# A four-layer vision tower: an expert's first products moved into the preceding stage, two recurrence products moved to another engine, and dummy products in a softmax

## The chip, the cores and the metric

The kernel runs on all eight cores of one Trainium2 chip. Each core computes 4 of the 32 images, by the same program and without talking to the others. The metric is the device time of the slowest core in microseconds (us); every time below is in us unless marked ns. TensorE is the matrix engine, VectorE the elementwise engine, ScalarE the engine of activation functions, GpSimd a fourth one; the profile calls them PE, DVE, ACT and POOL, and the weight loads of the matrix engine PEld.

## What is computed

A token stage is followed by four layers of attention and experts, each as `h = h + f(layernorm(h))`, in float32, on 37 tokens of 256 numbers for each image. The pieces that matter here:

```python
# layer 0 attention, 16 heads of 16: a decaying sum over the tokens
upd = (1.0 - k)[..., :, None] * v[..., None, :]
_, kv = associative_scan(combine, (k[..., :, None], upd), axis=1)
h = einsum('nthd,nthde->nthe', q, kv) @ out_w.T + out_b
# layer 2 experts begin with an attention of 16 heads of 16
attn = softmax(einsum('bqhd,bkhd->bhqk', q, k) / sqrt(16), axis=-1)
# layer 3 attention: a gated sum over the tokens
state = state * exp(g_t) + v_t * k_t;  out_t = einsum('bhvk,bhk->bhv', state, q_t)
# layer 3 experts: 8 experts with 128 slots each
logits = einsum('bnd,esd->bnes', xn, sn)          # xn, sn: normalised tokens and slots
dispatch = softmax(logits, axis=1)                # over the tokens
combine = softmax(logits.reshape(b, n, e * s), axis=-1)
slots = einsum('bnd,bnes->besd', xn, dispatch)
h = gelu(einsum('besd,edh->besh', slots, w1) + b1)
out = einsum('bmd,bnm->bnd', einsum('besh,ehd->besd', h, w2) + b2, combine)
```

Since the dispatch weights of a slot sum to one, the kernel raises the 37 tokens to 1024 numbers first (`xn @ w1 + b1`) and mixes them into slots afterwards.

## The kernel before

Four images make 148 columns (COLS), in two tiles of 74 rows. Every stage is a block in which each engine has its own program, written out by hand in order; engines meet by semaphores only. An engine carries out its instructions strictly in the order written, so a wait holds back all that stands behind it on that engine. Weights of experts stream through a ring of four buffers (`load_item`), each refilled when its expert is done; the first items of layer 3 (10 to 13) are loaded during the experts of layer 2. `keep_warm(n, bank)` (L129 to L132) issues n dummy products of 128x128, each of which is two instructions in the profile, as every float32 product is.

**Recurrence 1** (`decayed_sums`, L410) and **recurrence 2** (`gated_sums`, L1808) have eight rounds each. In a round TensorE spreads keys or steps over the 128 partitions, VectorE scans over time (L571, L2003), GpSimd multiplies the scanned state by the query into `read` (L592, L2020), and TensorE sums `read` up (`sum_up`, L494 and L1897; recurrence 1 sums two rounds at once). Behind the last sum ScalarE copies it (L550, L1956), and the output products or the transposes follow. In recurrence 2 five dummies stand ahead of each of the last two sums.

**Softmax** (`MaskedSoftmax.tensor_program`, L1008) serves two attentions. In each round i TensorE issues the scores of item i, the transposes of item i - 2 and the mixing of item i - 3 (L963), VectorE finds the maximum and subtracts it, and ScalarE takes the exponential and copies the transposed weights (L951). The attention of layer 1 has 4 items, that of layer 2 has 8. After the last round single dummies stand between the transposes.

**Slot weights** (`slot_weights`, L2080) is the first stage of layer 3's experts. TensorE makes the logits (L2127) and transposes them for the combine softmax (L2135). VectorE subtracts maxima, ScalarE takes exponentials. The dispatch weights of expert e are split into three float32r parts: two are the rounded value (ScalarE, L2181, for e = 0, 1, 2, 4, 6, GpSimd, L2251, for 3, 5, 7), the third is the rest (GpSimd, L2255). Six dummies stand ahead of the turns. Then TensorE turns them expert by expert (`turn_dispatch`, L2145) into banks 0 to 3 of its accumulator memory (PSUM, eight banks), and ScalarE (even e) or VectorE (odd e) copies each out (`keep`, L2119) so that the bank is free again. `turn_combine` (L2153) turns the combine weights into banks 4 to 7, ScalarE copies them (L2192). VectorE also forms sums of the dispatch weights (L2230) and of the combine weights (L2226), and reciprocals (L2241); TensorE turns the latter sums (L2165), ScalarE copies them (L2208).

**Experts of layer 3** (`soft_experts`, L2258). For each expert TensorE raises the tokens in four pairs of 128-row blocks (`raise_pair`, L2316), into banks 4 and 5 by turns. ScalarE writes the high parts with the bias (`split_high`, L2415), VectorE the low part (`split_low`, L2450), TensorE turns them (L2328, half an expert and one image at a time), ScalarE and VectorE copy (`keep_up`, L2401), TensorE forms the products to the slots (L2340), ScalarE applies gelu (L2424), TensorE draws the result back to tokens (L2350) and lowers it (L2360). The next expert's pairs are laid between the steps of the current one by `PAIRS_AT`; the first expert's four pairs stand in a row at the head, each from the third on waiting for the low parts of the pair two before, and ScalarE loads its gelu table between the second and the third:

```python
                for pair in range(KH):
                    split_high(0, pair)
                    if pair == 1:
                        nc.scalar.preload_act_table_set(GELU_TABLES)
```

The turns wait for all of the slot weights' copies and for `ident_rounded`, the float32r identity that ScalarE makes at its head (L2405), and the column sums' copy stands ahead of both.

## Time and profile before

| | |
|---|---|
| median of 3 runs | 468.43 (467.95 to 468.93) |
| the profiled execution, slowest core's device time | 471.02 |
| its span, first to last instruction, core 1 | 469.2 |
| spans of cores 0 to 7 | 468.5, 469.2, 467.1, 465.2, 466.9, 465.5, 466.5, 463.8 |
| granted clock of cores 0 to 7, mean | 0.979, 0.975, 0.983, 0.986, 0.980, 0.985, 0.980, 0.989 |
| busy, share of the span, core 1 | PE 92%, PEld 84%, DVE 45%, ACT 41%, POOL 11% |

The profile is one execution, taken on every core; where no core is named, it is the slowest, core 1. PEclk is the clock that TensorE was granted, as a share of the full 2.4 GHz; 0.5 is 1.2 GHz. A timeline row gives the start, the time from the start of the first to the end of the last of the merged instructions, engine and line, operation, what is written and read, and in brackets the idle time before and what ended it. Matmuls overlap, so a PE row ends later than the engine could begin the next one; the PEld rows show the rate of issue better.

### The profile page before, as it was taken

How to read it: one execution, taken by the hardware profiler on the slowest of the kernel's cores; microseconds unless marked ns; L12 is line 12 of the kernel's file. 1: busy time of each engine (PE TensorE's matmuls, PEld its weight loads, DVE VectorE, ACT ScalarE, POOL GpSimd, SP SyncE). 2: the span in 40 equal slices, each digit the busy share in tenths (PEclk: the TensorE clock that was granted, in tenths of full speed). 3: DMA queues.
4: the chain of work that ended last, by engine and by line, in shares of the span. 5: the costliest groups of instructions: out<-in, count | busy, mean ns of one | idle time of the engine just before them, and what ended most of it. 6: DMA issues, size and time to landing. Idle time of an engine off the chain costs nothing. (4 is left out here: it accounts for less than half of the span.)

```text
span 469.2 us, 8531 instructions; the slowest of 8 cores (463.8 to 469.2 us)
## 1 busy us (share of the span) xinstructions
PE 431.8 (92%) x3332; PEld 393.3 (84%) x3332; DVE 209.9 (45%) x533; ACT 194.1 (41%) x441; POOL 49.6 (11%) x55
## 2 busy tenths in 40 slices
PE   7888989989889899999888878899999999999995
PEld 6746868876667899999877867799999999999995
DVE  1583544556454384232249656543332423323321
ACT  3203142056442442353162216776365545546430
POOL 1180000100220040000005312100000000000000
PEclk9998999998998899999999999999999999999999
DMA  8991296190000029888840000000050432500000
GB/s 224 295 341 62 84 331 218 41 328 19 0 1 1 3 70 245 234 249 250 250 140 1 0 1 0 1 2 2 0 180 18 163 93 89 179 1 2 1 0 14
DMA packets 7231, 48.53 MB, mean 103 GB/s; under 512 B 852, under 2 KB 1384, under 8 KB 1800
## 3 DMA queue, kind: packets, MB, share of 16 engines
q1 hardware_dynamic: 6996, 47.75, 33.1%
q8 instruction: 27, 0.44, 0.4%
q10 hardware_dynamic: 196, 0.24, 0.2%
q14 instruction: 12, 0.10, 0.1%
HBM read 47.83 MB, written 0.15 MB: 102 GB/s over the span
## 5 line engine op out<-in xcount | busy, mean ns | idle before, releaser
L2424 ACT ACTIVATE l3f_hid<-ps,l3f_mean_scale 128x512 f32<-128x512 f32 x64 | 44.4, 694 | 54.1 <-PE ps L2340 54.1
L2350 PE MATMUL ps<-l3f_combT,l3f_hid 128*128 128x37 f32 x512 | 61.4, 278 | 0.0
L2350 PEld LDWEIGHTS ps<-l3f_combT,l3f_hid 128*128 128x128 f32 x512 | 59.8, 192 | 0.0
L132 PE MATMUL ps<-warm 128*128 128x128 f32 x326 | 45.6, 292 | 5.8 <-PEq L93 3.3
L2450 DVE SCALAR_TENSOR_TENSOR l3f_upT<-ps,pack_l3f,l3f_upT 128x148 fp32r<-128x148 f32 x64 | 20.8, 368 | 63.5 <-ACT l3f_upT L2415 63.5
L132 PEld LDWEIGHTS ps<-warm 128*128 128x128 f32 x326 | 42.5, 205 | 8.1 <-issue 5.7
L2316 PE MATMUL ps<-xT,ring 128*128 128x148 f32 x256 | 38.9, 296 | 0.8 <-DVE l3f_upT L2450 0.8
L2360 PE MATMUL ps<-l3f_backT,ring 128*128 128x148 f32 x256 | 38.5, 295 | 0.7 <-DVE l3f_backT L2459 0.7
L2328 PEld LDWEIGHTS ps<-l3f_ident,l3f_upT 128*111 128x111 f32 x256 | 34.9, 177 | 4.3 <-DVE l3f_upT L2450 0.6
L1625 PE MATMUL ps<-xT,ring 128*128 128x148 f32 x256 | 35.7, 300 | 0.9 <-ACT l2m_share L1698 0.9
L2415 ACT ACTIVATE l3f_upT<-ps,pack_l3f 128x296 fp32r<-128x296 f32 x64 | 29.3, 514 | 16.0 <-PE ps L2316 16.0
L1666 PE MATMUL ps<-l2m_hid,ring 128*128 128x148 f32 x256 | 35.8, 303 | 0.0
L1625 PEld LDWEIGHTS ps<-xT,ring 128*128 128x128 f32 x256 | 34.6, 200 | 1.1 <-ACT l2m_share L1698 1.1
L1666 PEld LDWEIGHTS ps<-l2m_hid,ring 128*128 128x128 f32 x256 | 35.0, 202 | 0.2 <-issue 0.2
L2316 PEld LDWEIGHTS ps<-xT,ring 128*128 128x128 f32 x256 | 33.7, 190 | 1.0 <-DVE l3f_upT L2450 1.0
L2360 PEld LDWEIGHTS ps<-l3f_backT,ring 128*128 128x128 f32 x256 | 33.9, 190 | 0.8 <-issue 0.7
L2328 PE MATMUL ps<-l3f_ident,l3f_upT 128*111 128x128 f32 x256 | 33.2, 252 | 0.5 <-DVE l3f_upT L2450 0.5
L1727 DVE TENSOR_TENSOR l2m_hid<-l2m_act_out,l2m_share 128x148 f32<-128x148 f32 x56 | 19.8, 362 | 30.9 <-ACT l2m_act_out L1704 30.7
L2340 PE MATMUL ps<-l3f_up,l3f_to_slots 111*128 111x512 f32 x64 | 31.2, 488 | 0.0
L2401 DVE CAST l3f_up<-ps 111x512 fp32r<-111x512 f32 x32 | 22.0, 687 | 18.1 <-PE ps L2328 18.1
L1704 ACT ACTIVATE l2m_act_out<-ps,pack_l2f 128x148 f32<-128x148 f32 x56 | 20.8, 385 | 16.9 <-PE ps L1625 8.0
L2459 DVE COPY l3f_backT<-ps 128x296 f32<-128x296 f32 x32 | 14.9, 467 | 23.3 <-PE ps L2350 23.0
(466 smaller groups left out, 635.6 us busy)
## 6 DMA issues: line engine op xcount, KB each, us to landing
ring<-in_experts_dram SPq DMA_DIRECT2D x36, 1024.0 KB, 9.2
pack_l2a<-in_pack_l2a_dram SPq DMA_DIRECT2D x1, 1684.0 KB, 23.5
pack_l<-in_pack_l_dram SPq DMA_DIRECT2D x1, 1662.0 KB, 15.8
pack_l3a<-in_pack_l3a_dram SPq DMA_DIRECT2D x1, 1299.0 KB, 9.3
pack_l2f<-in_pack_l2f_dram SPq DMA_DIRECT2D x1, 1072.0 KB, 20.6
pack_l3f<-in_pack_l3f_dram SPq DMA_DIRECT2D x1, 1058.0 KB, 12.4
pack_l0a<-in_pack_l0a_dram SPq DMA_DIRECT2D x1, 1025.0 KB, 10.6
ring<-in_tok_w_dram SPq DMA_DIRECT2D x2, 384.0 KB, 6.8
```

Source lines behind the costliest of these rows:

```text
L132: self.nc.tensor.matmul(self.ps[:, bank, :128], self.warm[:, :], self.warm[:, :], start=True, stop=True)
L1625: mm = self.nc.tensor.matmul(self.raised_in(c), self.w1(e)[:, k, f * 128:(f + 1) * 128], self.m.xT[:, k, :], start=(k == 0), stop=(k == KD ...
L1666: mm = nc.tensor.matmul(back.sums[:, d, :], self.w2(e)[:, f, d * 128:(d + 1) * 128], hid[:, e % 2, f, :], start=False, stop=(e == E - 1 an ...
L1704: nc.scalar.activation(act_out[:, c % 4, :], self.raised_in(c), ACT.Gelu_apprx_tanh, bias=b1[:, e, f:f + 1]).then_inc(S["gelued"], 1)
L2316: mm = nc.tensor.matmul(raised_token(e, f), w1(e)[:, k, f * 128:(f + 1) * 128], m.xT[:, k, :], start=(k == 0), stop=(k == KD - 1))
L2328: mm = nc.tensor.matmul(m.ps[:STACK, 2 + half, q * 128:(q + 1) * 128], upT[:, e % 2, half * KH + q, s, :, :].rearrange("p c t -> p (c t)") ...
L2340: nc.tensor.matmul(m.ps[:, half, :], to_slots[:STACK, e, s, :], up[:, n % 2, half * HALF:(half + 1) * HALF], start=True, stop=True).then_i ...
L2350: mm = nc.tensor.matmul(m.ps[:, 6, f * T:(f + 1) * T], hid[:, n % 2, f * 128:(f + 1) * 128], combT[:, e, s * T:(s + 1) * T], start=True, s ...
L2360: mm = nc.tensor.matmul(back.sums[:, d, :], w2(e)[:, f, d * 128:(d + 1) * 128], backT[:, e % 2, f, :], start=False, stop=(e == E - 1 and f ...
L2401: copy(up[:, n % 2, half * HALF:(half + 1) * HALF], m.ps[:STACK, 2 + half, :]).then_inc(up_kept[half], 1)
L2415: nc.scalar.activation(upT[:, e % 2, f, :, 0:PARTS:2, :], src, ACT.Identity, bias=b1[:, e, f:f + 1]).then_inc(S["high"], 1)
L2424: nc.scalar.activation(hid[:, n % 2, half * HALF:(half + 1) * HALF], m.ps[:, half, :], ACT.Gelu, scale=mean_scale[:, e, s:s + 1]).then_inc ...
```

## The change

Five things are edited. (1) In both recurrences GpSimd does seven products instead of eight, and VectorE does the last one behind its last scan; the last `sum_up` waits for a new semaphore, `last_read`. (2) Of the dummies ahead of the last sum of recurrence 2 three of five stay. (3) In the softmax a dummy into bank 5 follows the scores of each item from the fifth on. (4) In the slot weights the dummies go, and the first expert's four pairs are multiplied there, two ahead of the turns, two behind turn 3; each pair has a bank of its own (2 to 5), so the turns alternate between banks 0 and 1 instead of four, and each from the third on waits for the copy of the one two before. The high and low parts of these pairs are laid between the copies of ScalarE and VectorE. GpSimd rounds the dispatch weights of all e from 2 on. (5) `soft_experts` begins without them, and ScalarE's table load stands ahead of its first copy.

```diff
                         dve.wait_ge(S["q_summed"], 1)
                         nc.vector.tensor_tensor(vq[:, :, :], m.ps[:, QSUM_BANK, :WIDE].rearrange("p (s t) -> p s t", t=T),
                                                 v[:, :, 1:], ALU.mult).then_inc(S["vq_made"], 1)
+                dve.wait_ge(S["scanned"], ROUNDS)
+                dve.wait_ge(S["q_kept"], 1)
+                dve.wait_ge(S["gathered"], ROUNDS - 4)
+                nc.vector.tensor_tensor(read[:, (ROUNDS - 1) % 4, :, :, :], state[:, (ROUNDS - 1) % 3, :, :, 1:],
+                                        qT[:, :, :].rearrange("p (o s) t -> p o s t", o=1).broadcast_to([128, PER, RUNS, T]),
+                                        ALU.mult).then_inc(S["last_read"], 1)
                 m.stream_ready = (S["added"], TILES)
                 for t in range(TILES):
             def _(pool):
                 norm.pool(pool)
                 pool.wait_ge(S["q_kept"], 1)
-                for i in range(ROUNDS):
+                for i in range(ROUNDS - 1):
                     pool.wait_ge(S["scanned"], i + 1)
...
         last = self.items - 1
         for i in range(self.items):
             scores(i)
+            if i >= 4:
+                self.m.keep_warm(1, 5)
             if i >= self.TURN:
                 self.tensor_turn(pe, i - self.TURN)
...
                     mm.then_inc(S["spread_done"], 1)
 
                 def sum_up(i):
-                    pe.wait_ge(S["was_read"], i + 1)
+                    if i == ROUNDS - 1:
+                        pe.wait_ge(S["last_read"], 1)
+                    else:
+                        pe.wait_ge(S["was_read"], i + 1)
                     k, g = divmod(i, GROUPS)
                     if i == 0:
...
                 pe.wait_ge(S["q_kept"], 2 * ROUNDS - 2)
                 m.keep_warm(5)
                 sum_up(ROUNDS - 2)
-                m.keep_warm(5)
+                m.keep_warm(3)
                 sum_up(ROUNDS - 1)
                 m.keep_warm(1)
...
                                                  gates[:, i // GROUPS, :, :].rearrange("p e n -> p (e n)"),
                                                  upd[:, i % 2, :, :].rearrange("p e n -> p (e n)"), 0.0,
                                                  ALU.mult, ALU.add).then_inc(S["scanned"], 1)
+                dve.wait_ge(S["scanned"], ROUNDS)
+                dve.wait_ge(S["q_kept"], 2 * ROUNDS)
+                dve.wait_ge(S["gathered"], ROUNDS - 3)
+                nc.vector.tensor_tensor(read[:, (ROUNDS - 1) % 3, :, :], state[:, (ROUNDS - 1) % 2, :, :],
+                                        qs[:, (ROUNDS - 1) % 2, :, :], ALU.mult).then_inc(S["last_read"], 1)
                 m.stream_ready = (S["stored"], TILES)
                 for t in range(TILES):
             @block.gpsimd
             def _(pool):
                 norm.pool(pool)
-                for i in range(ROUNDS):
+                for i in range(ROUNDS - 1):
                     pool.wait_ge(S["scanned"], i + 1)
                     pool.wait_ge(S["q_kept"], 2 * i + 2)
...
+class RaisedTokens:
+
+
+
+    FIRST = 10
+    KH = KF // 2
+
+    def __init__(self, nc, m, ctx):
+        self.nc, self.m = nc, m
+        self.upT = m.sbuf(ctx, "l3f_upT", [128, 2, KF, NSEQ, PARTS, T], F32R)
+        self.made, self.high, self.low = (m.sem("l3f_" + n) for n in ("upT_made", "high", "low"))
+
+    def w1(self, e):
+        return self.m.ring[(self.FIRST + e) % RING][:, :ITEM // 2].rearrange("p (k f) -> p k f", k=KD)
+
+    def token(self, e, f):
+
+        pair = f // 2
+        return self.m.wide(2 + pair if e == 0 else 4 + pair % 2, 2)[:, f % 2, :]
+
+    def tensor(self, pe, e, pair):
+
+        if pair == 0:
+            self.m.wait_item(pe, self.FIRST + e, 0)
+        if e > 0:
+            pe.wait_ge(self.low, 2 * (e * self.KH + pair - 1))
+        for f in (2 * pair, 2 * pair + 1):
+            for k in range(KD):
+                mm = self.nc.tensor.matmul(self.token(e, f), self.w1(e)[:, k, f * 128:(f + 1) * 128], self.m.xT[:, k, :],
+                                           start=(k == 0), stop=(k == KD - 1))
+        mm.then_inc(self.made, 1)
+
+    def scalar(self, act, e, pair):
+
+        act.wait_ge(self.made, e * self.KH + pair + 1)
+        for f in (2 * pair, 2 * pair + 1):
+            src = self.token(e, f).rearrange("p (s o t) -> p s o t", o=1, t=T).broadcast_to([128, NSEQ, 2, T])
+            self.nc.scalar.activation(self.upT[:, e % 2, f, :, 0:PARTS:2, :], src, ACT.Identity,
+                                      bias=self.m.w["l3f_b1"][:, e, f:f + 1]).then_inc(self.high, 1)
+
+    def vector(self, dve, e, pair):
+        dve.wait_ge(self.high, e * KF + 2 * pair + 2)
+        for f in (2 * pair, 2 * pair + 1):
+            self.nc.vector.scalar_tensor_tensor(self.upT[:, e % 2, f, :, 1, :],
+                                                self.token(e, f).rearrange("p (s t) -> p s t", t=T),
+                                                self.m.w["l3f_b1"][:, e, f:f + 1], self.upT[:, e % 2, f, :, 0, :], ALU.add,
+                                                ALU.subtract).then_inc(self.low, 1)
...
             eng.wait_ge(D_["turned"], e + 1)
-            copy(to_slots[:STACK, e, :, :].rearrange("p s n -> p (s n)"), m.ps[:STACK, e % 4, :]).then_inc(kept[e % 2], 1)
+            copy(to_slots[:STACK, e, :, :].rearrange("p s n -> p (s n)"), m.ps[:STACK, e % 2, :]).then_inc(kept[e % 2], 1)
...
                 def turn_dispatch(e):
                     pe.wait_ge(D_["low"], e + 1)
-                    if e >= 4:
-                        pe.wait_ge(kept[e % 2], (e - 4) // 2 + 1)
+                    if e >= 2:
+                        pe.wait_ge(kept[e % 2], e // 2)
                     for s in range(NSEQ):
-                        mm = nc.tensor.transpose(m.ps[:STACK, e % 4, s * SL:(s + 1) * SL],
+                        mm = nc.tensor.transpose(m.ps[:STACK, e % 2, s * SL:(s + 1) * SL],
                                                  parts[:, e, s, :, :].rearrange("p c t -> p (c t)").bitcast(F32), m.ident[:, :])
...
-                m.keep_warm(6, 0)
+                raised.tensor(pe, 0, 0)
+                raised.tensor(pe, 0, 1)
                 for e in range(E):
                     turn_dispatch(e)
                     if e % HALF == 1:
                         turn_combine(e // HALF)
+                    if e == 3:
+                        pe.wait_ge(C_["kept"], 2)
+                        raised.tensor(pe, 0, 2)
+                        raised.tensor(pe, 0, 3)
                 pe.wait_ge(C_["csummed"], TILES)
                 pe.wait_ge(C_["kept"], 3)
                 for t in range(TILES):
...
                 split_high(1)
                 exp_combine(0)
                 exp_combine(1)
-                for e in range(2, E):
-                    if e % 2 == 0:
-                        split_high(e)
-                        keep(act, nc.scalar.copy, e - 2)
-                    if e % HALF == 3:
-                        keep_combine(e // HALF)
-                keep(act, nc.scalar.copy, E - 2)
+                raised.scalar(act, 0, 0)
+                keep(act, nc.scalar.copy, 0)
+                keep_combine(0)
+                keep(act, nc.scalar.copy, 2)
+                raised.scalar(act, 0, 1)
+                keep(act, nc.scalar.copy, 4)
+                raised.scalar(act, 0, 2)
+                keep_combine(1)
+                keep(act, nc.scalar.copy, 6)
+                raised.scalar(act, 0, 3)
                 act.wait_ge(C_["c_turned"], 1)
...
                 keep(dve, nc.vector.tensor_copy, 1)
                 sum_dispatch(0)
+                raised.vector(dve, 0, 0)
+                keep(dve, nc.vector.tensor_copy, 3)
                 sum_combine(0)
-                keep(dve, nc.vector.tensor_copy, 3)
                 sum_dispatch(1)
                 keep(dve, nc.vector.tensor_copy, 5)
+                raised.vector(dve, 0, 1)
                 sum_combine(1)
                 dve.wait_ge(D_["summed"], 2)
                 nc.vector.reciprocal(mean_scale[:, :, :], mean_scale[:, :, :]).then_inc(D_["inverted"], 1)
                 nc.vector.reciprocal(out_scale[:, :], out_scale[:, :]).then_inc(C_["inverted"], 1)
                 keep(dve, nc.vector.tensor_copy, 7)
+                raised.vector(dve, 0, 2)
+                raised.vector(dve, 0, 3)
...
                 for e in range(E):
-                    if e > 1 and e % 2 == 1:
+                    if e > 1:
                         pool.wait_ge(D_["expd"], e // HALF + 1)
                         nc.gpsimd.tensor_copy(parts[:, e, :, 0:2, :], twice(e)).then_inc(D_["pool_high"], 1)
-                        pool.wait_ge(D_["pool_high"], e // 2)
+                        pool.wait_ge(D_["pool_high"], e - 1)
                     else:
-                        pool.wait_ge(D_["high"], 1 + e // 2 + (e > 0))
+                        pool.wait_ge(D_["high"], e + 1)
                     nc.gpsimd.tensor_tensor(parts[:, e, :, 2, :], disp[:, e, :, :], parts[:, e, :, 0, :],
                                             ALU.subtract).then_inc(D_["low"], 1)
...
-                    pe.wait_ge(S["low"], e * KF + (half + 1) * KH)
+                    pe.wait_ge(raised.low, e * KF + (half + 1) * KH)
...
-                pe.wait_ge(combT_kept, TILES)
-                for pair in range(KH):
-                    raise_pair(0, pair)
                 m.wait_loaded(pe, "rows16")
                 pe.wait_ge(combT_kept, 2 * TILES)
                 pe.wait_ge(csumT_kept, 1)
...
-                for pair in range(KH):
-                    split_high(0, pair)
-                    if pair == 1:
-                        nc.scalar.preload_act_table_set(GELU_TABLES)
+                nc.scalar.preload_act_table_set(GELU_TABLES)
                 act.wait_ge(mean_scale_made, 1)
                 keep_up(act, nc.scalar.copy, 0)
...
-                for pair in range(KH):
-                    split_low(0, pair)
                 keep_up(dve, nc.vector.tensor_copy, 1)
```

What is left out here removes `raise_pair` and `split_low` in favour of the methods of the new class, and hands the object through.

## Rows read from the trace of the kernel before

**Rows 1.** Chain of waits, slowest core (1): start us, us, what

```profile
292.08 3.76 PE ps L2145 x16
...
301.05 1.28 ACT L2430
```

**Rows 2.** Timeline, core 1, end of recurrence 1: start us, us, what [idle before]

```profile
24.56 8.46 DVE L571 TENSOR_TENSOR_SCAN l0a_state<-ps,l0a_kT 128x608 f32<-128x608 f32 x6
...
33.10 1.32 POOL L592 TENSOR_TENSOR l0a_read<-l0a_state,l0a_qT 128x592 f32<-128x592 f32 x1 [0.16 <-DVE l0a_state L571]
...
34.47 1.20 PE L494 MATMUL ps<-l0a_read,l0a_gather 128*32 128x296 f32 x8 [0.51 <-POOL l0a_read L592]
```

**Rows 3.** One line's instructions, the same product elsewhere: ns min/median/max

```profile
L1519 DVE TENSOR_TENSOR l2f_own<-l2f_kT,pack_l2f x1: 775/775/775, 128.1 to 128.1; 128x592 f32<-128x592 f32 x1
```

**Rows 4.** Timeline, core 1, end of recurrence 2

```profile
262.71 2.01 DVE L2003 TENSOR_TENSOR_SCAN l3a_state<-l3a_gates,l3a_upd 128x592 f32<-128x592 f32 x1
...
264.51 1.21 PEld L132 LDWEIGHTS ps<-warm 128*128 128x128 f32 x10
...
264.79 1.44 POOL L2020 TENSOR_TENSOR l3a_read<-l3a_state,l3a_qs 128x592 f32<-128x592 f32 x1 [1.32 <-DVE l3a_state L2003]
...
266.29 1.27 PE L1897 MATMUL ps<-l3a_read,ident 128*128 128x148 f32 x8 [0.38 <-POOL l3a_read L2020]
```

**Rows 5.** One line's instructions, the scans of recurrence 2

```profile
L2003 DVE TENSOR_TENSOR_SCAN l3a_state<-l3a_gates,l3a_upd x8: 1391/2015/2039, 243.8 to 262.7; 128x592 f32<-128x592 f32 x8
```

**Rows 6.** Timeline, core 1, softmax of layer 2

```profile
141.79 0.61 PEld L963 LDWEIGHTS ps<-l2f_v,l2f_sm_turnedP 128*74 128x74 f32 x8 [0.31 <-ACT l2f_sm_turnedP L951]
...
143.84 0.47 PE L132 MATMUL ps<-warm 128*128 128x128 f32 x2
```

**Rows 7.** Stretches, core 1: each engine busy, then PEclk, DMA share, GB/s

```profile
144.00:150.00 6.00, 5.98 (x40) 4.90 (x41) 1.23 (x4) 0.71 (x2) 0.00 (x0) 0.72 0.01 3
292.00:296.00 4.00, 3.92 (x22) 3.78 (x23) 2.38 (x4) 2.43 (x6) 3.47 (x9) 0.57 0.00 0
```

**Rows 8.** The same view, core 5

```profile
288.00:296.00 8.00, 7.92 (x44) 7.51 (x43) 4.16 (x7) 3.45 (x10) 2.23 (x6) 0.57 0.01 2
```

**Rows 9.** Timeline, core 0, slot weights and head of the experts

```profile
286.99 1.42 PEld L132 LDWEIGHTS ps<-warm 128*128 128x128 f32 x12
...
289.25 0.93 PEld L2145 LDWEIGHTS ps<-ident,l3d_parts 128*111 128x111 f32 x8 [0.84 <-POOL l3d_parts L2255]
...
290.42 0.69 DVE L2119 CAST l3f_to_slots<-ps 111x512 fp32r<-111x512 f32 x1 [0.58 <-PE ps L2145]
...
290.98 0.19 ACT L2185 ACTIVATION_READ_ACCUMULATOR l3c_comb<-ps,l3c_mx 74x1 f32 x1
...
291.42 0.57 ACT L2119 CAST l3f_to_slots<-ps 111x512 fp32r<-111x512 f32 x1
...
292.12 0.69 PE L2145 MATMUL ps<-ident,l3d_parts 128*111 128x128 f32 x4 [1.22 <-POOL l3d_parts L2255]
...
297.14 2.06 PEld L2316 LDWEIGHTS ps<-xT,ring 128*128 128x128 f32 x16
...
298.51 1.85 ACT L2415 ACTIVATE l3f_upT<-ps,pack_l3f 128x296 fp32r<-128x296 f32 x4 [0.64 <-PE ps L2316]
...
300.38 1.28 ACT L2430 ACT_TABLE_LOAD   x1
...
304.58 0.19 PEld L2340 LDWEIGHTS ps<-l3f_up,l3f_to_slots 111*128 111x128 f32 x1
```

**Rows 10.** Groups by line, core 0, 286 to 300: busy, mean ns, idle

```profile
L2255 POOL TENSOR_TENSOR l3d_parts<-l3d_disp,l3d_parts 128x148 fp32r<-128x148 f32 x8 | 3.7, 473 | 11.5 <-ACT l3d_parts L2181 11.3
...
L2226 DVE TENSOR_REDUCE l3c_csum<-l3c_comb 74x8 f32<-74x1024 f32 x2 | 2.4, 1204 | 0.0
...
L2230 DVE TENSOR_REDUCE l3f_mean_scale<-l3d_disp 128x16 f32<-128x592 f32 x2 | 1.5, 760 | 0.0
...
L2450 DVE SCALAR_TENSOR_TENSOR l3f_upT<-ps,pack_l3f,l3f_upT 128x148 fp32r<-128x148 f32 x2 | 0.7, 368 | 1.6 <-ACT l3f_upT L2415 1.6
```

52 lines of the change are left out of this document (15 added, 37 removed).

## The prediction, made before the changed kernel was run

> **What bounds the kernel now.** I read the table of engines, the chain of waits, the timeline around each edited place and the granted clock. The matrix engine is busy for most of the span, and from the first product of layer 3's experts to the end the chain is a nearly closed line of its matmuls; that part is left as it is, apart from its very first expert. Ahead of it the chain changes engine often: [rows 1] show it waiting for turned copies of the slot weights and then for a table load of ScalarE that stands between two splits of the first expert. So what the change can win lies in stretches where a chain of hand-overs, not the matrix engine's work, sets the time. There are four.
>
> **Last product of recurrence 1.** The last scan ends at 24.56 + 8.46 = 33.02, GpSimd starts its product at 33.10, needs 1.32, and the matrix engine begins to sum at 34.47 [rows 2]. On VectorE a product of the same shape, two SBUF operands of 128x592, takes 0.78 [rows 3]; behind its own scan it can start at about 33.06, end at 33.84 and release the sum at 33.88. That is 0.6 us less. The bias products that stand in front are over by then, and ScalarE's copy and the output matmuls hang on the sum, so all of it reaches the next stage. Bounds: 0 if VectorE needs as long as GpSimd, 0.6 if it needs what the row says. I take 0.6, since the row has the same shape and operands.
>
> **Last product of recurrence 2.** The scan ends at 262.71 + 2.01 = 264.72, GpSimd works from 264.79 for 1.44, and the sum begins at 266.29 [rows 4]. On VectorE: 264.76, plus 0.78, sum at 265.59, which is 0.7 less. The fillers ahead of that sum are ten weight loads in 1.21 from 264.51, so until 265.72, later than 265.59; with three instead of five they end at 265.24. Without that cut 0.13 would be lost. Bounds as before, 0 to 0.7; I take 0.7. All that follows (copy, turn, normalisation) is one chain, so this arrives too.
>
> [Rows 5] show that the scan of recurrence 2 takes 1.39 the first time, when GpSimd is idle, and about 2.02 in the other seven, which run beside GpSimd's products. The Trainium skill, SBUF — State Buffer, section "Who interferes with whom", says that a VectorE instruction with two SBUF inputs contends with a GpSimd instruction that reads SBUF. By that rule the moved product, beside which GpSimd has nothing to do, isn't slowed, while the subtractions that the change puts beside GpSimd's splits in the slot weights might each lose one GpSimd piece; they have one large SBUF input, so I leave the sum as it is. The last scan stays beside GpSimd's seventh product and stays slow.
>
> **Fillers in the softmax.** Only the attention of layer 2 with 16 heads has items 4 to 7, so four fillers are added, each a dummy product of two records; twelve weight loads of that kind take 1.42 [rows 9], so 0.24 each. In two rounds the matrix engine waits once for ScalarE's copy: 0.31 at 141.79 [rows 6], and the same 3.2 us earlier. Two fillers (0.48) stand in each such pair of rounds, so 0.17 is left over, twice: 0.3 lost. Bounds: 0, and 0.95 if nothing is hidden. I take 0.3, as the waiting rounds are in the trace. What they could win is the clock: the granted clock of the slowest core is 0.72 from 144 to 150 [rows 7]; with 0.5, that is 1.2 GHz, as the other level it stands at 1.2 GHz for over half of it, and this costs up to 1.7. All eight cores show such a fall near there. But it begins behind the two old dummies at 143.84 [rows 6], and the last new filler comes about 2.8 ahead of them. What the engine does right ahead of the fall (products of 17 columns, waits for ScalarE) is unchanged. So I count nothing for the clock.
>
> **Slot weights and first expert.** Here I lay the new order over core 0, whose clock doesn't fall in this stage. Before: the first product to the slots is at 304.58 [rows 9]. After, in each engine's new order:
> - TensorE: pairs 0 and 1 of the raised tokens stand where the dummies stood, from 286.99. Sixteen weight loads take 2.06, so they end at 289.05, before the first turn could begin at 289.25 [rows 9]. They cost nothing; the cover is the wait for the first splits, and without it the 0.65 by which they outlast the dummies would be paid.
> - GpSimd does the splits of e = 2, 4, 6 as well. With a copy and a subtraction of at most 0.47 each [rows 10], six of them follow 289.6 and end near 295.2, each ahead of its turn below.
> - There are two banks instead of four, so turn 2 must wait for ScalarE's copy 0. ScalarE's exponentials end at 290.98 + 0.19 = 291.17; a pair of high parts takes 0.93 and a copy 0.57 [rows 9]: copy 0 is done at 292.7. Turn 2 starts there, not at 292.12 [rows 9]. This is the new wait: 0.6 more idle for TensorE, and turns, the second two pairs and everything behind queue for it. Turns 2 and 3 are over at 293.7, pairs 2 and 3 (2.06) at 295.8, turns 4 and 5 at 296.8.
> - VectorE: copy 1 (0.69) begins at 290.42 as before; the sum (0.76) and the low parts of pair 0 (two of 0.37) bring it to 292.8 with the wait for their high parts, and copy 3 waits until 293.7 [rows 9, 10]. Then copy, sum over slots (1.20) and sum (0.76) give 296.4; copy 5 waits until 296.8; copy, low parts 1 (0.7), sum over slots, two small reciprocals (0.4), copy 7 and low parts 2 and 3 are 0.7 + 0.7 + 1.2 + 0.4 + 0.7 + 1.3 = 5.0, so 301.8.
> - ScalarE: from 292.7 the combine copies (0.7) and copy 2 give 294.0, high parts 1 give 294.9; copy 4 waits for turn 4 (296.3) and ends at 296.9; high parts 2, combine copies, copy 6 and high parts 3 give 300.0, the column sums and the rounded identity (0.3 each) 300.6, the table load (1.28 [rows 9]) 301.9. The load, moved out from between the splits, ends beside VectorE's last low parts; if they ended sooner it would be the next thing waited for.
> - TensorE then turns the second half at 301.9, ScalarE's copy of the first (0.6) ends at 302.5, and the first product to the slots starts at 302.6. This is 2.0 earlier than 304.58.
>
> What goes from the path are the four pairs at the head of the experts, 2.06 twice, and the waits on each other's halves between them. What is late next is VectorE, with 9.7 us of work behind 290.42 (the terms above without the waits), and ScalarE with 9.8 behind 291.17. Bounds: without any wait ScalarE would end at 301.0 and the gain be 3.6; if each of the six turns waited another half copy (0.3) it would be 0.2. I take 2.0, the replay. From the first product to the slots on, the stream is the same and its length is set by the matrix engine.
>
> **Sum.** 0.6 + 0.7 + 2.0 - 0.3 = 3.0 us less. The profiled execution took 471.02 with a span of 469.2; it would take 468.0. It stood 2.6 above the median of 468.43, so for the median I forecast 465.4. With every term at its worse bound (0, 0, 0.2, -0.95) the kernel would be 0.75 slower, with every one at its better bound (0.6, 0.7, 3.6, 0) 4.9 faster.
>
> **Rivals.**
> A. The forecast, 465.4, chance 0.50.
> B. The fillers keep the clock up in the softmax. For it: every core falls there, so all would gain. Against: the fall begins behind them. It gives another 1.7, 463.7. Chance 0.15.
> C. The clock falls in the slot weights. The matrix engine's idle time before turn 2 grows from 1.22 [rows 9] to about 1.9, and behind it now stand two pairs without a gap. Four of the cores fall there already; on the slowest the clock is 0.57 from 292 to 296 [rows 7], which is 1.7 us of clock in a stretch that before had slack for 1.0 of it. With the second pairs in it the slack is gone: 3.0 - 1.7 = 1.3, and 0.3 of the 0.7 that this core had lost is not lost anew: 466.8. For it also: the wait is new. Against: pairs 0 and 1 stream more columns than the dummies did. Chance 0.20.
> The Trainium skill, TensorE: Matmul & The Clock Gate, section "HAM oscillation — how this bites in real kernels", says that waits between bursts of matmuls send the engine back to half rate, so that the next burst starts cold. By that rule this is the case to expect.
> D. VectorE is the new bound of the slot stage (only 1.0 gained), the fillers cost 0.9 and the clock falls as in C: 0.6 + 0.7 + 1.0 - 0.9 - 1.7 = -0.3, no change that can be seen, 468.7. Chance 0.10.
> E. Slower: one mechanism, the half clock over the whole slot stage. Core 5 shows 0.57 over eight us [rows 8]. From 289.2 to 298.6 TensorE has eight turns (two take 0.93 [rows 9]), two turns of the combine weights (1.3 by the time between the turns) and two pairs (2.06): 7.1 us of work and 2.3 of waits. All at half: 7.1 - 2.3 = 4.8 more, 1.8 slower than before, 470.2. It decides from about 6 us of work at half on. Against: no core but one is down that long. Chance 0.05.
>
> **How the numbers follow.** A measurement of this kernel tells about 0.2%, 0.9 us, from no change. Faster by more: A, B and C, 0.85. Within it: D, 0.10. Slower: E, 0.05. The range takes in B with 0.8 for the unknown costs on its far side, C with both moved products at 0 (1.3 less), and stops short of D and E: 462.9 to 468.0. A's own range is 464.2 to 466.6.
>
> **What would show it.** In the new profile the sums of both recurrences start 0.87 behind the last scan (1.45 and 1.57 before); VectorE's product takes 0.78 there; from the start of pair 0 (of the dummies before) to the first product to the slots lie 15.6 us on a core at full clock, 17.6 before; TensorE waits about 1.9 for turn 2; the table load comes behind the copy of the column sums. In the softmax the waits for ScalarE's copy are gone, and the fall of the clock is still there behind it. The prediction is wrong in its mechanism if VectorE's products take over 1.2, if the stage of the slot weights is not at least 1 us shorter on undisturbed cores, or if the sum of the clock's falls changes by more than the parts do.

## The result, and the profile after

The changed kernel takes 0.9955 of the time before, 95% interval 0.9939 to 0.9971: 2.1 us less (1.4 to 2.9). The forecast was 3.0. The order of work won more than was forecast; a fall of the clock that was not in the sum took part of it back. The profiled execution took 467.2, its slowest core (0) a span of 465.4. (Executions in which some cores of a die ran at a lower mean clock and took over 1.5% longer are left out of all comparisons.)

The timeline of core 0, at the ends of both recurrences and then TensorE through the slot weights into the experts:

```profile
27.68 6.97 DVE L573 TENSOR_TENSOR_SCAN l0a_state<-ps,l0a_kT 128x608 f32<-128x608 f32 x5
...
34.69 0.78 DVE L583 TENSOR_TENSOR l0a_read<-l0a_state,l0a_qT 128x592 f32<-128x592 f32 x1
35.58 0.68 PEld L496 LDWEIGHTS ps<-l0a_read,l0a_gather 128*32 128x32 f32 x8 [0.43 <-issue]
...
260.05 2.01 DVE L2016 TENSOR_TENSOR_SCAN l3a_state<-l3a_gates,l3a_upd 128x592 f32<-128x592 f32 x1
...
261.85 0.76 PEld L132 LDWEIGHTS ps<-warm 128*128 128x128 f32 x6
...
262.09 0.77 DVE L2023 TENSOR_TENSOR l3a_read<-l3a_state,l3a_qs 128x592 f32<-128x592 f32 x1
262.92 1.05 PEld L1910 LDWEIGHTS ps<-l3a_read,ident 128*128 128x128 f32 x8 [0.30 <-DVE l3a_read L2023]
...
283.68 2.18 PE L2126 MATMUL ps<-xT,ring 128*128 128x148 f32 x16
285.84 1.13 PE L2212 MATMUL ps<-ident,l3d_parts 128*111 128x128 f32 x8
286.81 0.68 PE L2220 MATMUL ps<-ident,l3c_comb 74*128 74x74 f32 x8
289.17 1.10 PE L2212 MATMUL ps<-ident,l3d_parts 128*111 128x128 f32 x8 [1.69 <-ACT l3f_to_slots L2186]
290.10 2.18 PE L2126 MATMUL ps<-xT,ring 128*128 128x148 f32 x16
...
293.51 1.19 PE L2212 MATMUL ps<-ident,l3d_parts 128*111 128x128 f32 x8
295.62 0.29 PE L2237 MATMUL ps<-ident,l3c_csum 74*8 74x74 f32 x2 [0.93 <-DVE l3c_csum L2301]
296.38 0.74 PE L2429 MATMUL ps<-l3f_csumT,pack_rows 8*128 8x148 f32 x4 [0.46 <-ACT l3f_csumT L2283]
...
298.38 0.79 PE L2399 MATMUL ps<-l3f_up,l3f_to_slots 111*128 111x512 f32 x1 [0.17 <-ACT l3f_up L2457]
298.97 0.87 PE L2387 MATMUL ps<-l3f_ident,l3f_upT 128*111 128x128 f32 x4
299.64 2.28 PE L2126 MATMUL ps<-xT,ring 128*128 128x148 f32 x8
...
305.14 0.52 PE L2387 MATMUL ps<-l3f_ident,l3f_upT 128*111 128x128 f32 x4
305.49 1.22 PE L2126 MATMUL ps<-xT,ring 128*128 128x148 f32 x8
```

Read from the top. The scan ends at 34.65 and the loads of the sum start at 35.58, 0.93 behind it ([rows 2]: 1.45). In recurrence 2 the scan ends at 262.06 and the sum starts 0.86 later ([rows 4]: 1.57); the six loads of the dummies end at 262.61, ahead of it. In the slot weights TensorE waits 1.69 for ScalarE's copy ahead of turn 2, and then again, 0.93 and 0.46, on both sides of the turns of the column sums. From the first weight load of pair 0 (283.57) to that of the first product to the slots (298.38) lie 14.8 ([rows 9]: from the dummies 17.6).

The last rows are the surprise. Four turns take 0.87 at 298.97 and 0.52 at 305.14, eight matmuls of a pair 2.28 and 1.22: the same work at half and at full clock. The view of stretches of the same core (busy time of PE, PEld, DVE, ACT, POOL, then PEclk) shows it beside what came ahead:

```profile
292.00:294.00 2.00, 2.00 (x23) 1.94 (x22) 1.60 (x4) 1.25 (x3) 0.00 (x0) 1.00 0.00 0
294.00:296.00 2.00, 0.98 (x8) 0.58 (x6) 2.00 (x6) 2.00 (x7) 0.00 (x0) 1.00 0.00 0
296.00:298.00 2.00, 1.62 (x12) 1.41 (x12) 1.55 (x5) 1.97 (x5) 0.00 (x0) 1.00 0.00 0
298.00:300.00 2.00, 1.83 (x10) 1.57 (x9) 0.69 (x1) 1.12 (x3) 0.00 (x0) 0.52 0.02 4
300.00:302.00 2.00, 2.00 (x9) 2.00 (x9) 0.00 (x0) 0.51 (x2) 0.00 (x0) 0.50 0.00 0
302.00:304.00 2.00, 2.00 (x10) 1.88 (x10) 1.10 (x3) 1.44 (x3) 0.00 (x0) 0.50 0.00 0
304.00:306.00 2.00, 2.00 (x14) 1.94 (x13) 0.15 (x1) 0.89 (x3) 0.00 (x0) 0.77 0.00 0
```

TensorE is half idle from 294 to 296 and has gaps until 298; on this core the clock falls at the first product to the slots and stays at 1.2 GHz for seven us, though from 300 on the engine has no gap at all. On cores 1, 2, 5, 6 and 7 it falls up to 2.0 ahead of that product, behind the turns of the column sums: there the eight turns in front of it take 1.56 to 1.62 instead of 1.17. The kernel before has smaller gaps in this place. Its core 0, from the turns of the column sums to the four pairs, and the two stretches there in which TensorE works least:

```profile
297.06 0.29 PE L2165 MATMUL ps<-ident,l3c_csum 74*8 74x74 f32 x2 [0.48 <-DVE l3c_csum L2226]
297.19 2.23 PE L2316 MATMUL ps<-xT,ring 128*128 128x148 f32 x16
300.24 2.28 PE L2316 MATMUL ps<-xT,ring 128*128 128x148 f32 x16 [0.82 <-DVE l3f_upT L2450]
```

```profile
296.00:298.00 2.00, 1.52 (x15) 1.31 (x13) 1.88 (x4) 1.25 (x4) 0.00 (x0) 1.00 0.00 0
298.00:300.00 2.00, 1.42 (x12) 1.20 (x10) 0.47 (x2) 1.45 (x4) 0.00 (x0) 1.00 0.03 8
```

To see what the fall costs, take the view of a single line: the products to the slots, first and last start. Before (core 0) and after (core 0):

```profile
L2340 PEld LDWEIGHTS ps<-l3f_up,l3f_to_slots x64: 190/190/192, 304.6 to 453.4; 111*128 111x128 f32 x64
```

```profile
L2399 PEld LDWEIGHTS ps<-l3f_up,l3f_to_slots x64: 190/190/337, 298.4 to 450.3; 111*128 111x128 f32 x64
```

The first starts 6.2 earlier but the last only 3.1: this stream took 148.8 and now takes 151.9. The same view on each core, for the four stretches with which the experiments are read (the slot stage goes from the first slot logits to the first product to the slots, the experts from the first to the last of these; the rounds of the softmax from the first scores of the 16 heads to the two old dummies, [rows 6]):

| | before, cores 0 to 7 | after, cores 0 to 7 |
|---|---|---|
| recurrence 1, first scan to last sum | 13.6 to 13.7 | 13.1 to 13.2 |
| recurrence 2, first scan to last sum | 23.3 to 23.4 | 22.6 |
| softmax rounds | 13.29 | 13.54 |
| slot stage | 23.4, 24.1, 23.4, 23.4, 24.0, 25.7, 24.0, 23.4 | 20.6, 20.9, 20.7, 20.5, 20.6, 20.8, 20.6, 20.6 |
| experts | 148.8 on each | 151.9, 151.3, 151.5, 150.5, 150.4, 151.4, 151.7, 151.7 |

The means: slot stage 23.9 to 20.7, 3.3 less; experts 148.8 to 151.3, 2.5 more. With 0.5 and 0.7 from the recurrences and 0.25 for the fillers this makes 1.7 less, inside the interval of the measurement. The spans of the two profiles differ by 0.2 to 6.6 a core and say less: falls of the clock elsewhere (near 8, 42, 115 and 145 us) come and go from core to core in every profile of this study, and in the one of before die 0 also had a clock of about 0.81 in parts of 176 to 228, which no other shows. This is why the experiments are read by stretches.

### The profile page after: what moved, and what is told of

The parts are those of the page before. It is cut to its first block and busy times, and to the rows that moved or that the text cites. A ratio compares the mean times of both kernels' runs of the same rounds, so it can differ in the third digit from the quotient of the medians.

```text
span 465.4 us, 8516 instructions; the slowest of 8 cores (460.3 to 465.4 us)
## 1 busy us (share of the span) xinstructions
PE 428.9 (92%) x3324; PEld 390.4 (84%) x3324; DVE 210.9 (45%) x535; ACT 192.3 (41%) x438; POOL 48.1 (10%) x56
## 5 line engine op out<-in xcount | busy, mean ns | idle before, releaser
L2141 DVE SCALAR_TENSOR_TENSOR l3f_upT<-ps,pack_l3f,l3f_upT 128x148 fp32r<-128x148 f32 x64 | 20.7, 366 | 64.7 <-ACT l3f_upT L2135 64.7
L132 PE MATMUL ps<-warm 128*128 128x128 f32 x318 | 44.2, 288 | 5.8 <-PEq L93 3.3
L132 PEld LDWEIGHTS ps<-warm 128*128 128x128 f32 x318 | 41.2, 201 | 8.8 <-issue 5.7
L2126 PE MATMUL ps<-xT,ring 128*128 128x148 f32 x256 | 40.9, 306 | 0.0
L1635 PE MATMUL ps<-xT,ring 128*128 128x148 f32 x256 | 35.4, 298 | 0.9 <-ACT l2m_share L1708 0.9
L2126 PEld LDWEIGHTS ps<-xT,ring 128*128 128x128 f32 x256 | 35.7, 200 | 0.0
L1635 PEld LDWEIGHTS ps<-xT,ring 128*128 128x128 f32 x256 | 34.3, 198 | 1.1 <-ACT l2m_share L1708 1.1
L1676 PE MATMUL ps<-l2m_hid,ring 128*128 128x148 f32 x256 | 33.5, 289 | 0.0
L1737 DVE TENSOR_TENSOR l2m_hid<-l2m_act_out,l2m_share 128x148 f32<-128x148 f32 x56 | 19.8, 362 | 29.5 <-ACT l2m_act_out L1714 29.3
L1676 PEld LDWEIGHTS ps<-l2m_hid,ring 128*128 128x128 f32 x256 | 32.6, 190 | 0.2 <-issue 0.2
L1714 ACT ACTIVATE l2m_act_out<-ps,pack_l2f 128x148 f32<-128x148 f32 x56 | 20.8, 384 | 16.1 <-PE ps L1635 7.4
L2500 DVE COPY l3f_backT<-ps 128x296 f32<-128x296 f32 x32 | 14.9, 465 | 22.7 <-PE ps L2409 22.1
## 6 DMA issues: line engine op xcount, KB each, us to landing
pack_l2a<-in_pack_l2a_dram SPq DMA_DIRECT2D x1, 1684.0 KB, 22.3
pack_l2f<-in_pack_l2f_dram SPq DMA_DIRECT2D x1, 1072.0 KB, 22.2
pack_l3f<-in_pack_l3f_dram SPq DMA_DIRECT2D x1, 1058.0 KB, 13.2
```

What stands on the lines that cost most here:

```text
L132: self.nc.tensor.matmul(self.ps[:, bank, :128], self.warm[:, :], self.warm[:, :], start=True, stop=True)
L1635: mm = self.nc.tensor.matmul(self.raised_in(c), self.w1(e)[:, k, f * 128:(f + 1) * 128], self.m.xT[:, k, :], start=(k == 0), stop=(k == KD ...
L1676: mm = nc.tensor.matmul(back.sums[:, d, :], self.w2(e)[:, f, d * 128:(d + 1) * 128], hid[:, e % 2, f, :], start=False, stop=(e == E - 1 an ...
L1714: nc.scalar.activation(act_out[:, c % 4, :], self.raised_in(c), ACT.Gelu_apprx_tanh, bias=b1[:, e, f:f + 1]).then_inc(S["gelued"], 1)
L2126: mm = self.nc.tensor.matmul(self.token(e, f), self.w1(e)[:, k, f * 128:(f + 1) * 128], self.m.xT[:, k, :], start=(k == 0), stop=(k == KD ...
```

## The experiments

"Less" and "more" are against the kernel before, worked out from the ratio of the times.

**One part alone, three times.** The hunks of the diff were applied separately: those of the two recurrences, that of the softmax, and those of slot weights and experts.

> Only the two last read products are moved to the vector engine (with the fillers of recurrence 2 cut from five to three). Theory: the parts add up, and each hand-over saves what its own rows say. Recurrence 1 (first scan to last sum) goes from 13.6 to 13.1-13.2 us and recurrence 2 from 23.3 to 22.6 us on every core, together 1.2 us less time; the slot stage (first slot logits to first product to the slots) stays at 23.4 to 25.7 us and the experts at 148.8 us. Rival: it is the moment at which the head of the experts arrives that decides whether the clock falls there. Then this kernel, which arrives 1.2 us earlier, shows experts of 150.4 us or more on some cores and wins 0 to 1.2 us only.

Ratio 0.9968 (0.9953 to 0.9984), 1.5 less. Recurrence 1 takes 13.1 to 13.2, recurrence 2 22.5 to 22.6, the slot stage 23.3 to 23.4 and the experts 148.8 on every core. The term of 1.2 (0.5 and 0.7 in the trace) stands, and the moment of arrival does not bring a fall into the head of the experts.

> Only the slot weights and the first expert are changed. Theory: the new order has waits of the matrix engine where the four pairs at the head of the experts had been a block without gaps, and the clock falls for it: the slot stage takes 20.5 to 20.9 us on every core (23.4 to 25.7 before), but the experts 150.4 to 151.9 us (148.8 before), so the time is 0.4 to 1.2 us less. Rival: the fall in the changed kernel came from where the moved moments happened to lie; then with this part alone most cores show experts of 148.8 us and the time is 2.9 us less.

Ratio 0.9982 (0.9961 to 1.0002), 0.8 less. Slot stage 20.5 to 20.8 on seven cores (22.3 on core 3), experts 150.4 to 151.7 on all eight. The fall in the experts belongs to this part of the change. Core 3 has a fall of its own besides, behind the wait for turn 2; the next two pairs take 3.85 where they take 2.18 at full clock:

```profile
286.39 1.10 PE L2194 MATMUL ps<-ident,l3d_parts 128*111 128x128 f32 x8 [1.67 <-ACT l3f_to_slots L2168]
287.33 3.85 PE L2108 MATMUL ps<-xT,ring 128*128 128x148 f32 x16
```

> Only the four fillers in the softmax of layer 2 are added. Theory: the engine pays for them where the round had no wait, 0.3 us in all, and the falls of the clock near 142 to 158 us stay; time 0 to 0.5 us longer. Rival: they keep the clock up; then no core, or fewer than half of them, shows a granted clock under 0.9 between 140 and 160 us, and the time is 1.7 us less.

Ratio 0.9979 (0.9964 to 0.9995), 1.0 less, where the theory had 0 to 0.5 more. The trace shows the cost of 0.25 (13.53 in the rounds against 13.29) and a fall on every core between 140 and 160. The time contradicts both the theory and the trace's own sum, so two further comparisons were made below.

**Which wait brings the clock down?** Dummies were put into the waits of the changed kernel's slot stage: five ahead of turn 2, four and two around the turns of the column sums. All three kernels are parts of this diff, with either the first or the last two hunks left out in two of them:

```diff
                 for e in range(E):
+                    if e == 2:
+                        pe.wait_ge(C_["expd"], 2)
+                        m.keep_warm(5, 7)
                     turn_dispatch(e)
...
+                pe.wait_ge(raised.low, 2)
+                m.keep_warm(4, 2)
                 pe.wait_ge(C_["csummed"], TILES)
...
+                m.keep_warm(2, 2)
                 m.wait_loaded(pe, "rows16")
```

> The changed kernel, with dummy products in its waits: five ahead of turn 2 of the slot weights (wait 1.7 us), four ahead of the turns of the column sums (0.9 us), two ahead of the bias products (0.5 us). They fill waits only, so the slot stage stays at 20.6 us, or up to 20.9. Theory: the waits bring the clock down. Then the experts take 148.8 to 149.5 us instead of 150.4 to 151.9, and the time is 2.5 us less than the changed kernel's, 4.6 us less than before. Rival: the clock falls for another reason (the stage as a whole streams less than it did with four pairs in a block). Then the experts stay at 150.4 us or more on most cores and the time is the changed kernel's, 2.1 us less than before.

Ratio 0.9917 (0.9891 to 0.9942), 3.9 less. Slot stage 20.5 to 20.6, experts 148.8 on seven cores and 150.4 on core 1. Expected were 4.6 less. Why core 1 still falls, with all three waits filled, stays open.

> The changed kernel with the five dummies ahead of turn 2 of the slot weights alone. If the new wait of 1.7 us there is what brings the clock down, the experts take 148.8 us on most cores, as with all eleven dummies, and the time is 3.9 us less than before. If the later waits (0.9 and 0.5 us, at the column sums) do it, the experts still take 150.4 to 151.9 us and the time stays at the changed kernel's, 2.1 less. If both take part, one fall is left on some cores: 150.4 us, and about 3 less.

Slot stage 20.5 to 20.9, experts 150.4 to 151.7 on every core. The ratio, 0.9977 (0.9924 to 1.0030), can be told neither from no change nor from the changed kernel. Stretches of core 4:

```profile
290.00:294.00 4.00, 2.61 (x25) 2.18 (x24) 3.60 (x10) 3.89 (x11) 0.00 (x0) 1.00 0.00 0
294.00:298.00 4.00, 4.00 (x21) 3.63 (x20) 1.58 (x5) 2.90 (x4) 0.00 (x0) 0.62 0.01 2
298.00:302.00 4.00, 4.00 (x20) 3.88 (x18) 1.25 (x3) 1.48 (x3) 0.00 (x0) 0.53 0.00 0
```

> The changed kernel with the six dummies at the column sums alone (four ahead of their turns, two ahead of the bias products). If the wait ahead of turn 2 is the cause, the experts take 150.4 to 151.9 us on every core and the time is 2.1 us less than before; if the later waits are, they take 148.8 us and the time is 3.9 less; if both take part, 150.4 on some cores and about 3 less.

Ratio 0.9915 (0.9868 to 0.9963), 4.0 less. Slot stage 20.5 to 20.6, experts 148.8 on all eight cores. Core 0, the stretches and then the timeline:

```profile
290.00:294.00 4.00, 4.00 (x39) 3.88 (x37) 3.60 (x6) 2.69 (x7) 0.35 (x1) 1.00 0.00 0
294.00:298.00 4.00, 3.80 (x28) 3.08 (x27) 2.79 (x9) 3.38 (x7) 0.00 (x0) 1.00 0.00 0
298.00:302.00 4.00, 4.00 (x34) 3.88 (x33) 1.78 (x5) 3.58 (x9) 0.00 (x0) 1.00 0.01 2
```

```profile
287.72 1.10 PE L2212 MATMUL ps<-ident,l3d_parts 128*111 128x128 f32 x8 [1.67 <-ACT l3f_to_slots L2186]
...
293.08 1.06 PE L132 MATMUL ps<-warm 128*128 128x128 f32 x8
294.17 0.29 PE L2239 MATMUL ps<-ident,l3c_csum 74*8 74x74 f32 x2
294.30 0.66 PE L132 MATMUL ps<-warm 128*128 128x128 f32 x4
```

The wait of 1.67 ahead of turn 2 is still there, on all eight cores, and does no harm in this profile; six dummies (1.7 us of work) in the waits at the column sums keep the clock at 1.00. So the fall in the experts comes from the later waits, not from the one that rival C names. Which of the two later ones does it, or whether it takes both, no run shows, as they were only filled together. Rival C's own fall is real but rare: of the 32 cores of the four profiles without dummies ahead of turn 2 (the changed kernel, the slot part alone, the one above, and the one without softmax fillers below), two fell there, core 3 of the slot part and core 1 of the kernel without fillers (slot stage 22.3 and 22.2, that is 1.7 and 1.6 more). In the kernel before, the four pairs of the first expert stood behind the column sums' turns, and the wait ahead of these was 0.48; the change took this block away and made the wait longer. What each of these two does to the clock was not tested apart.

**Softmax fillers, taken away and doubled.** First the changed kernel without them:

> The changed kernel without the four fillers in the softmax of layer 2. From the first scores of its 16 heads to the two old dummies the changed kernel takes 13.54 us, the kernel before 13.29. Theory: the fillers cost these 0.25 us and do nothing else that lasts; then this kernel is 0.2 to 0.3 us faster than the changed one (2.3 less than before), and the stretch from the two old dummies to the block of 22 takes 5.8 us or more on nearly all cores. Rival: the fillers delay the fall of the clock on part of the cores (4.4 us instead of 5.8 in that stretch on cores 0 and 3 of the changed kernel), and since the slowest core counts, the kernel without them is up to 1 us slower than with them.

Ratio 0.9956 (0.9941 to 0.9972), against 0.9955 with them. Rounds 13.29 on every core. With them the stretch from the old dummies to the block of 22 is 4.39 on cores 0 and 3 and 5.8 on the rest, without them 5.8 on six cores, 6.8 and 7.3 on two. The recurrences alone (1.5 less) and the slot part alone (0.8 less) add up to 2.3, and the kernel with both and without fillers takes 2.1 less, so these parts add within the noise.

**The retuned order.** The changed kernel with ScalarE's and VectorE's waits used (the table load and the rounding of the identity are taken from the head of the experts), five dummies ahead of turn 2 and two ahead of the bias products:

```diff
                 raised.scalar(act, 0, 1)
+                nc.scalar.preload_act_table_set(GELU_TABLES)
+                nc.scalar.activation(raised.ident[:, :], m.ident[:, :], ACT.Copy).then_inc(raised.ident_rounded, 1)
                 keep(act, nc.scalar.copy, 4)
...
                 keep(act, nc.scalar.copy, 6)
-                raised.scalar(act, 0, 3)
                 act.wait_ge(C_["c_turned"], 1)
                 nc.scalar.activation(csumT[:, :], m.ps[:E, 6, :COLS], ACT.Copy).then_inc(C_["c_kept"], 1)
+                raised.scalar(act, 0, 3)
...
                 raised.vector(dve, 0, 0)
+                sum_combine(0)
                 keep(dve, nc.vector.tensor_copy, 3)
-                sum_combine(0)
                 sum_dispatch(1)
+                sum_combine(1)
                 keep(dve, nc.vector.tensor_copy, 5)
                 raised.vector(dve, 0, 1)
-                sum_combine(1)
```

> The changed kernel in another order within the slot weights: the vector engine sums over the slots while it waits for turns 3 and 5, the scalar engine loads its table and rounds the identity while it waits for turn 4, and copies the column sums ahead of the high parts of pair 3; five dummies stand ahead of turn 2 and two ahead of the bias products. By the rows of the changed kernel the vector engine loses 1.1 of waits and the scalar engine's load of 1.28 goes into a wait of 1.49, so the first product to the slots comes 1.0 to 1.6 us earlier: slot stage 19.0 to 19.6 us instead of 20.6. With the waits filled or gone the experts take 148.8 us on most cores: 4.9 to 5.5 us less than before. Rival: the matrix engine is bound by the turns' waits for copies, which this leaves; then the stage stays within 0.3 of 20.6 us, and the time at that of the kernel with all dummies, 3.9 less.

Ratio 0.9883 (0.9842 to 0.9924), 5.5 less; 463.4 in the middle of four runs. Slot stage 19.7 to 19.8, just outside the 19.0 to 19.6 expected, experts 148.7 to 148.8 on every core. The gain over the changed kernel is 0.9 from the order and 2.5 from the clock.

> The retuned order, and besides this the first turn of the experts stands ahead of the bias products instead of behind them, in place of two dummies; two dummies stand ahead of the second turn. In the retuned kernel that turn starts at 291.17 us on core 6 though all it needs is there at 289.9; the scalar engine could copy it at 291.1 instead of 291.89. So the slot stage should take 18.8 to 19.0 us instead of 19.7, the experts 148.8, and the time 5.4 minus 0.8, that is 6.2 us less than before. Rival: the second turn, which waits for the low parts of pair 3, sets the start of the stream; then the first product comes 0.8 us earlier, the experts take 149.5, and nothing is won.

```diff
-                m.keep_warm(2, 2)
+                pe.wait_ge(ident_rounded, 1)
+                turn(0)
                 m.wait_loaded(pe, "rows16")
...
-                turn(0)
+                m.keep_warm(2, 0)
                 turn(1)
```

Its two runs took 462.9 each, beside 468.3 and 469.9 before, too few for an interval. Slot stage 19.4 to 19.5, experts 148.7 to 148.8. Core 6:

```profile
290.34 0.57 PE L2393 MATMUL ps<-l3f_ident,l3f_upT 128*111 128x128 f32 x4
291.13 0.74 PE L2437 MATMUL ps<-l3f_csumT,pack_rows 8*128 8x148 f32 x4 [0.21 <-ACT l3f_csumT L2289]
291.79 0.71 PE L132 MATMUL ps<-warm 128*128 128x128 f32 x4
292.50 0.60 PE L2393 MATMUL ps<-l3f_ident,l3f_upT 128*111 128x128 f32 x4
292.94 0.44 PE L2405 MATMUL ps<-l3f_up,l3f_to_slots 111*128 111x512 f32 x1
```

The first turn came forward, the product did not: it stands behind the second turn, as the rival has it, though the delay shows in the slot stage and not in the experts. Of the 0.8 expected, 0.2 to 0.3 are won in the slot stage.

On this kernel the fillers were tried once more:

> The same kernel with no fillers in the softmax of layer 2. Theory: fillers cost 0.25 us in the rounds (13.54 to 13.29) and only put the fall of the clock off; 0.2 to 0.3 us faster than the kernel with them. Rival: they spare the slowest core a second fall; then up to 1 us slower. The first comparison (0.9956 without, 0.9955 with) did not tell these apart.

463.1 and 463.3, against 462.9 twice: no difference that two runs each can tell. Rounds 13.29, the stretch behind them 5.8 on seven cores, 7.3 on one.

> The same kernel with two fillers instead of one in each of the four rounds of the softmax of layer 2. The first four cost 0.25 us in the rounds (13.54 against 13.29), since part of them lay in waits. Theory: no waits are left, so four more cost the full 0.24 each, 14.5 us for the rounds. If the fall of the clock behind the rounds hangs on how much the engine streams in them, it is gone on most cores (4.4 us instead of 5.8 to the block of 22, and no fall at 152 to 158 either): 0.5 us faster than with one. If it hangs on what follows (the waits behind the last dummies), it is only put off, as with one filler on 9 of 48 cores: 0.9 us slower.

465.0 and 465.1, 2.2 more than with one. The rounds take 14.2, 0.66 more, less than 0.24 a filler. Cores 0, 3, 6 and 7 have 4.4 behind them and no fall between 142 and 160; the other four still fall there, core 1 for seven us. On core 0:

```profile
144.64 0.47 PE L132 MATMUL ps<-warm 128*128 128x128 f32 x2
...
146.42 1.06 PE L1002 MATMUL ps<-pack_l2f,l2f_sm_mixT 128*74 128x256 f32 x4
...
149.03 2.62 PE L132 MATMUL ps<-warm 128*128 128x128 f32 x22
```

Over all profiles, the 4.4 is found on none of 48 cores without fillers, on 9 of 56 with one a round, and on 4 of 8 with two. On the nine the clock falls at 152 to 158 instead. So one filler at most puts the fall off, and two averted it on half of the cores of the one profile with them; but each core pays for them and the slowest one counts. Why the fillers alone measured 1.0 less stays open: the two pairs of kernels with and without them show nothing, nor does the trace.

**The cut from five to three dummies**, undone:

> The kernel with the two moved read products alone, but with the five fillers ahead of the last sum of recurrence 2 kept. The prediction has the fillers end at 0.13 us behind the moment at which the sum could start, so from the first scan to the last sum recurrence 2 should take 22.7 us instead of 22.6; if the fillers start earlier or are quicker, 22.6.

Recurrence 2 takes 22.6 on two cores and 22.7 on the other six (22.5 to 22.6 with three). On core 0 the first load of the last sum comes 21.79 behind the first scan, 21.72 with three dummies: 0.07 for a forecast of 0.13.

## Why the prediction was right, and where it was not

- **Recurrence 1**: forecast 0.6, trace 0.5. The product takes the 0.78 of [rows 3], but TensorE begins 0.11 behind its end instead of 0.04.
- **Recurrence 2**: forecast and trace 0.7, with the dummies out of the way as said; with five of them the loss is 0.07, half of the 0.13 forecast.
- **Fillers**: forecast 0.3, trace 0.25; nothing won on the clock, as said. The measurement of this part alone disagrees and was not reproduced.
- **Slot weights and first expert**: the order is the one of the replay, but the term was sized too small, 2.0 for 2.8. Laid over core 0 (3.4 earlier than in [rows 9]), turn 2 starts at 289.2 where the replay has 289.3, copy 4 at 292.75 for 292.9, and ScalarE's high parts of pair 3 end at 296.05 for 296.6, its rounded identity at 296.4 for 297.2, the table load at 297.7 for 298.5, the first product at 298.4 for 299.2. The error is 0.15 at copy 4, 0.55 at the high parts of pair 3 and 0.8 from the identity on, so it grows along ScalarE's list. I added durations of its rows, and the chain of waits of the changed kernel shows what I should have added:

```profile
292.75 0.59 ACT l3f_to_slots L2186
293.34 0.81 ACT l3f_upT L2135 x2
294.15 0.61 ACT l3f_combT L2264 x2
294.76 0.47 ACT l3f_to_slots L2186
295.24 0.81 ACT l3f_upT L2135 x2
```

The pair of high parts, 0.93 in the sum, holds the engine for 0.81, a copy of 0.57 for 0.47: when one instruction follows another without a wait, it starts about 0.1 before the end of the row ahead. The Trainium skill, ScalarE: Activation LUTs, section "What ACT_TABLE_LOAD costs", says that back-to-back activations overlap by about 93 ns; the trace agrees, with 0.10 to 0.15 a group here. Leaving out a loss for the subtractions beside GpSimd was right: a pair of them takes 0.65 at 288.59, where GpSimd works, and took 0.65 before, where it was idle. VectorE's list adds up to 9.8, not 9.7, which changes nothing.
- **"From the first product to the slots on, the stream is the same and its length is set by the matrix engine"**: this step failed. The instructions are the same, their clock was not, and it cost 1.6 to 3.1 per core. I had priced a fall in rival C, but at the wait ahead of turn 2, as one of 1.7 inside the stage, with 0.3 of it already paid. The runs put its cost behind the stage, on all eight cores, and its cause at the waits around the column sums: filling the wait ahead of turn 2 left the experts at 150.4 to 151.7, filling 0.93 and 0.46 gave 148.8 on every core. C's own fall, inside the stage, came on two of 32 cores and cost its 1.7 there. The Trainium skill, TensorE: Matmul & The Clock Gate, section "HAM oscillation — how this bites in real kernels", was quoted for rival C: waits send the engine back to half rate and the next burst starts cold. The waits of its example are for transfers and longer than any here, so the prediction leaned on it too far in calling C the case to expect. What these runs show is that waits of 0.93 and 0.46 were enough, and that the next burst, here the head of the experts, then ran at 1.2 GHz.
- The time, 2.1 less for 3.0, lies in A's own range (466.3, for 464.2 to 466.6) partly by luck, since it holds two errors of opposite sign: 0.8 too little won by the order, and 2.0 too little lost by the clock (2.5 in the experts, less the 0.5 by which falls in the slot stage had lengthened it before, mean 23.9 against 23.4 undisturbed). The stretches come to 3.0 + 0.8 - 2.0 - 0.1 = 1.7. What the prediction named as a sign that its mechanism is wrong, falls of the clock that change by more than the parts do, is what happened in the experts.

## What to carry to other kernels

When a dense block of matmuls is moved out of a stretch full of waits, look at what the stretch becomes without it: here four pairs were hidden in waits and won 2.8 us, and a clock of 1.2 GHz in the stage behind took 2.5 back until six dummies, which cost nothing, stood in the gaps that were left. Test the waits apart, since the longest one (1.7 us) had hardly any part in this and the two short ones together had nearly all. And replay a hand-written order with the distance from start to start of instructions that follow each other, not with the durations of their rows.

## What was not expected of the hardware

- The fall outlasts its cause: on core 0 TensorE had hardly a gap from 298 on and still ran at 1.2 GHz until about 305, which cost 3.1; on cores 3 and 4, with the same program, it cost 1.7 and 1.6.
- The longest wait is not the one that counts. A wait of 1.67 between dense blocks left the clock at 1.00 on 30 of the 32 cores on which no dummies fill it; waits of 0.93 and 0.46 with little work around them brought it down on every core of four profiles (the changed kernel, the slot part alone, the one without softmax fillers, and the one with dummies ahead of turn 2).
- Four dummies more in the softmax cost 0.66, where each takes 0.24 by itself, although the rounds showed hardly a wait any more.
